# Pair 5 is turned by DMA too, and a small memset of GpSimd closes its queue

## The chip, the cores and the metric

The kernel runs on one core of a Trainium2 chip. The metric is device time in microseconds (us); the number compared is the median of repeated runs. PE is the matmul engine (PEld its weight loads), DVE is VectorE, ACT is ScalarE, POOL is GpSimd, SP is SyncE, which here only issues DMAs.

## The reference

2048 tokens of 512 numbers pass two residual layers. The first is a layer norm and a SwiGLU of one of four experts, chosen by the token's id; an expert uses one 512x512 context matrix as gate, up and down weight. The second is a layer norm and a linear layer with weights and activations rounded to int8.

```python
for e in range(4):                        # expert of a token: min(id // 6250, 3)
    g = silu(einsum('bsd,fd->bsf', ln(x), ctx[e]))
    u = einsum('bsd,fd->bsf', ln(x), ctx[e])
    y = einsum('bsf,df->bsd', g * u, ctx[e])     # kept where the token's expert is e
x = x + tanh(g_xattn) * y
xq, xs = int8(ln(x)); wq, ws = int8(weight)      # one scale per token, one per output
x = x + tanh(g_ffn) * ((xq @ wq.T) * xs * ws + bias)
```

## The kernel before

The tokens are sorted by expert and gathered in T = 16 tiles of 128. Neighbouring tiles share an expert but for three borders, so J = 19 pairs (tile, expert) cover the work; for each pair j PE computes `first_product(j)` (12 matmuls on fp16 high and low parts, into one of two halves of `ps_h`), ACT takes `silu(j)` of it into `sil`, and DVE multiplies it with the product itself (`gated(j)`, L1127). The result must be turned (transposed) and split into a high and a low fp16 part `a_t` before PE can do `second_product(j)`, which adds to `ps_y`; DVE adds that to the tile in `xg` (`first_residual`, L1084).

There are two ways to turn a pair. **By PE**: `turn_a(j)` (L675, four fp32 128x128 transposes into `ps_h`), then ACT copies the high part out of `ps_h` (`a_high`, L523) and DVE subtracts for the low part (`a_low`, L1140), both in step j + 1. **By DMA** (pairs in `A_DMA`): ACT copies `sil` into `a_nat` (`a_high`, L519) as soon as `gated(j)` is done, DVE subtracts (`a_low`, L1136), and SP issues two transposing DMAs of 128 KB, `a_t` from `a_nat` (L295), all in step j.

The loop over s = 0 to 18 is written out by hand for each engine, and each engine takes its own list in order. In step s PE does `turn_rounded(s-6)` (L767), `first_product(s)` (L708 to L710), `int8_product(s-6)` (L780), `second_product(s-1)` (L733, L734, L738), and `turn_a(s)` where pair s is turned by PE. The int8 layer of tile i trails: `x1_stats`, `x1_centre` (L529), `x1_amax`, `x1_rstd` (L380) and `rounded` (L375) in step i + 5; in step i + 6 ACT's `quantized(i)` (L543) makes `q`, which `int8_product(i)` waits for. In step 5 alone ACT also does `ffn_ints` (L547, two copies of the turned int8 weight) and `step_row` (L586), behind `silu(5)`. Behind those stand the statistics and high parts of later x tiles (L481, L486, L497, L475). SP issues in step s a store of the bias row to the output (steps 3 to 6, L283, 1 MB each), the transposing DMA of an x tile (L288), and those of the pair. POOL scatters finished rows to the output with indirect DMAs (L393, L397); the last three close its list. SP waits for the landed scatters (L299), and a barrier of all engines (L37) with one DRAIN per engine ends the program.

```python
A_DMA = range(6, 18)                                     # L233
# ACT, step s:
if 0 <= s - 1 and s - 1 not in A_DMA: a_high(s - 1)
if 0 <= s - 6 < T: x1_scaled(s - 6); quantized(s - 6)
...
silu(s)
if s in A_DMA: a_high(s)
if s == 5: ffn_ints(0); ffn_ints(1); ...
```

Of the kernel before, what the change touches and what calls it, by code (L numbers as in the profile page):

```python
# [5 lines left out]
def routed_swiglu_and_int8_ffn(nc, x, token_ids, ctx, g_xattn, g_ffn, ffn_weight, ffn_bias, out):  # L6
# [5 lines left out]
    f32, f16, bf16 = mybir.dt.float32, mybir.dt.float16, mybir.dt.bfloat16  # L12
# [3 lines left out]
    P = 128  # L16
# [20 lines left out]
    with es:  # L37
        def sb(name, shape, dt):
            return es.enter_context(nc.sbuf_tensor(name, shape, dt))
# [27 lines left out]
        tile_hot = sb("tile_hot", [P, T, C], f16)  # L67
        tile_tok = sb("tile_tok", [P, T, C], f16)
        row_of = sb("row_of", [P, T], i32)


        starts = sb("starts", [P, E + 1], f32)
# [157 lines left out]
            return wt[:, bass.ds(e0 + (part * K + j) * D + f, n)]  # L230


        A_DMA = range(6, 18)  # L233

        def pe_before(j):
            return j - len([i for i in A_DMA if i < j])

        def dma_before(j):
            return j - pe_before(j)

        def wait_a_low(eng, j):
            if j in A_DMA:
                eng.wait_ge(R["aln"], dma_before(j) + 1)
            else:
                eng.wait_ge(R["alo"], pe_before(j) + 1)

        def wait_a_turned(eng, j, part):
            n = dma_before(j)
            eng.wait_ge(a_turned[n % 4][part], 16 * (n // 4 + 1))
# [8 lines left out]
        def _(sp):  # L258
# [18 lines left out]
            for s in range(J):  # L277
# [7 lines left out]
                for t in normed_at(s - 1):  # L285
                    if t >= BY_DMA:
# [3 lines left out]
                          .then_inc(x_turned[(t - BY_DMA) % 4], 16)  # L290
                if s in A_DMA:
                    for part, done in enumerate((R["ahn"], R["aln"])):
# [9 lines left out]
        def _(gp):  # L302
# [84 lines left out]
            def scatter(i):  # L387
                rows = bass.IndirectOffsetOnAxis(ap=row_of[:, i:i + 1], axis=0)
                if i == 0:
                    gp.wait_ge(biased_out, 16 * len(BIAS_STEPS))  # L390
                if i < BY_DVE_LAST:
                    gp.wait_ge(R["o"], i + 1)
                    gp.indirect_dma_start(out_rows, rows, o_[i % 4], None, bounds_check=N - 1,  # L393
                                          compute_op=ALU.add).then_inc(scattered[i % 4], 16)
                else:
                    gp.wait_ge(o_dve, i - BY_DVE_LAST + 1)
                    gp.indirect_dma_start(out_rows, rows, o_[i % 4], None, bounds_check=N - 1,  # L397
                                          oob_is_err=False).then_inc(scattered[i % 4], 16)
# [38 lines left out]
            x1_rstd(L)  # L437
            for i in range(L - 2, T):
                scatter(i)

        @block.scalar
        def _(act):
# [70 lines left out]
            def a_high(j):  # L513
                b = j % 2
                if j in A_DMA:
                    act.wait_ge(R["a"], j + 1)
                    if j - 2 in A_DMA:
                        wait_a_turned(act, j - 2, 0)
                    act.activation(a_nat[b][:, 0, :], sil[b][:, :], ACT.Copy).then_inc(R["ahn"], 1)  # L519
                else:  # L520
                    act.wait_ge(R["aT"], pe_before(j) + 1)
                    after(act, R["y"], j - 1)
                    act.activation(a_t[b][:, 0, :], ps_h[:, b * D:(b + 1) * D], ACT.Copy).then_inc(R["ahi"], 1)  # L523
# [38 lines left out]
            for s in range(J):  # L562
                if 0 <= s - 1 and s - 1 not in A_DMA:
                    a_high(s - 1)
# [701 lines left out]
```

## Time and profile before

| | us |
|---|---|
| median of 3 runs | 157.58 (157.47 to 157.65) |
| profiled execution, its own time | 157.35 |
| its span, first to last instruction | 155.6 |
| PE busy | 145.5 (93%) |
| DVE busy | 122.0 (78%) |
| POOL busy | 111.7 (72%) |
| ACT busy | 101.3 (65%) |
| PE's share of the chain that ended last | 76% |
| mean granted TensorE clock | 0.992 of full speed |

The span is shorter than the execution's own time by what lies around the first and the last instruction, 1.75 us. Busy shares are means over an opening, sixteen alike steps and a tail. The chain that ended last follows the last instruction back to what released it, step by step.

### The profile page before, as it was taken

The numbers are of one execution on the slowest core, as the hardware profiler recorded it, in microseconds if no ns is written. First come the engines' busy times: TensorE is split into PE (matmuls) and PEld (weight loads), VectorE is DVE, ScalarE is ACT, GpSimd is POOL, SyncE is SP. The second block draws the span as 40 slices with busy tenths as digits, with TensorE's granted clock in tenths as the row PEclk, the third lists the DMA queues.
The fourth block names the chain that finished last, engine by engine and source line by source line (L and its number), as shares of the span: only waits on it lengthen the run. The fifth ranks groups of instructions, "written<-read, shape, count | busy, mean of one in ns | idle before, by whom it ended". The sixth has DMA issues, their size and how long they took to land.

```text
span 155.6 us, 2994 instructions
## 1 busy us (share of the span) xinstructions
PE 145.5 (93%) x799; PEld 76.7 (49%) x808; DVE 122.0 (78%) x262; ACT 101.3 (65%) x205; POOL 111.7 (72%) x139
## 2 busy tenths in 40 slices
PE   6998899999999999999999999999999999999930
PEld 2584475765355554444444444444444444457410
DVE  4858899896596668988898898988778787699860
ACT  6956799599954798879769777754544536424510
POOL 7055876777839634569999999959568598898661
PEclk9999999999999999999999999999999999999996
DMA  4997849674894763547797789967753827627032
GB/s 165 327 326 206 311 110 366 171 217 123 275 371 148 274 195 143 110 92 98 144 131 123 133 118 134 144 95 141 105 76 63 128 52 92 94 41 135 2 121 83
DMA packets 32303, 24.05 MB, mean 155 GB/s; under 512 B 24736, under 2 KB 24736, under 8 KB 32288
## 3 DMA queue, kind: packets, MB, share of 16 engines
q1 hardware_dynamic: 28816, 15.47, 36.7%
q0 software_dynamic: 3328, 8.39, 28.3%
q8 instruction: 7, 0.11, 0.3%
q14 instruction: 8, 0.07, 0.1%
q10 hardware_dynamic: 144, 0.01, 0.1%
HBM read 9.71 MB, written 8.39 MB: 116 GB/s over the span
## 4 chain that ended last, share of the span: by engine, by line
PE 76%; DVE 6%; ACT 6%; issue 4%; DMA 2%; POOL 2%; POOLq 1%; ACTq 0%; DVEq 0%
PE ps_ya L733 10%; PE ps_h L708 10%; PE ps_ya L738 9%; PE ps_h L709 9%; PE ps_ya L734 9%; PE ps_h L710 9%; PE ps_ya L780 7%; PE ps_x L627 4%; DMA xg<-in_x_dram,row_of 2%; PE ps_q L767 2%; PE ps_h L675 1%; ACT unread L481 1%; PE ps_x L675 1%; PE ps_u L655 1%; ACT unread L475 1%
## 5 line engine op out<-in xcount | busy, mean ns | idle before, releaser
L708 PE MATMUL ps_h<-wt,x_t 128*128 (+1 forms) x76 | 28.8, 379 | 0.3 <-DVE x_t L997 0.3
L709 PE MATMUL ps_h<-wt,x_t 128*128 (+1 forms) x76 | 28.8, 379 | 0.0
L710 PE MATMUL ps_h<-wt,x_t 128*128 (+1 forms) x76 | 28.8, 379 | 0.0
L733 PE MATMUL ps_ya<-wt,a_t 128*128 (+1 forms) x72 | 27.3, 379 | 0.3 <-DVE a_t L1140 0.3
L734 PE MATMUL ps_ya<-wt,a_t 128*128 (+1 forms) x72 | 27.3, 379 | 0.0
L393 POOL DMA_INDIRECT out_dram<-ctx_sb,row_of x12 | 22.2, 1847 | 2.2 <-issue 2.2
L332 POOL DMA_INDIRECT xg<-in_x_dram,row_of x16 | 16.0, 1003 | 9.6 <-DVE row_of L940 5.8
L1084 DVE SCALAR_TENSOR_TENSOR xg<-ps_ya,y_coef,xg 128x512 f32 (+1 forms) x18 | 13.5, 749 | 7.9 <-PE ps_ya L738 7.8
L738 PE MATMUL ps_ya<-wt,a_t 128*128 (+1 forms) x72 | 18.6, 379 | 0.0
L529 ACT ACTIVATE ctx_sb<-xg,mv 128x512 f32<-128x512 f32 x16 | 11.5, 720 | 10.6 <-DVE mv L1100 8.9
L380 POOL TENSOR_TENSOR rs<-ve,half 128x1 f32<-128x1 f32 x16 | 9.2, 577 | 11.9 <-ACT ve L533 11.9
L341 POOL TENSOR_TENSOR rs<-ve,half 128x1 f32<-128x1 f32 x16 | 11.6, 724 | 7.1 <-ACT ve L486 3.7
L1107 DVE TENSOR_REDUCE amax<-ctx_sb 128x1 f32<-128x512 f32 x16 | 11.0, 686 | 5.7 <-ACT ctx_sb L529 5.7
L350 POOL TENSOR_SCALAR xn<-xg,nm,rs 128x512 f32<-128x512 f32 x16 | 13.8, 862 | 2.0 <-POOL rs L341 0.4
L385 POOL TENSOR_TENSOR ctx_sb<-ctx_sb,xg 128x512 f32<-128x512 f32 x12 | 15.2, 1263 | 0.0
L519 ACT ACTIVATE a_nat<-sil 128x512 f16<-128x512 f32 x12 | 7.6, 630 | 10.7 <-DVE sil L1127 10.7
L543 ACT ACTIVATE q<-ps_q 128x512 bf16<-128x512 int16 x15 | 8.8, 587 | 8.5 <-PE ps_q L767 8.5
L780 PE MATMUL ps_ya<-ffn_t,q 128*128 128x512 bf16 x52 | 13.8, 379 | 0.5
L510 ACT ACTIVATE sil<-ps_h,inv_h_bits 128x512 f32<-128x512 f32 x17 | 11.6, 684 | 2.7 <-PE ps_h L710 1.9
L1127 DVE SCALAR_TENSOR_TENSOR sil<-ps_h,a_bits,sil 128x512 f32<-128x512 f32 x17 | 12.8, 751 | 0.0
L710 PEld LDWEIGHTS ps_h<-wt,x_t 128*128 (+1 forms) x76 | 7.4, 98 | 8.9
L1151 DVE SCALAR_TENSOR_TENSOR ctx_sb<-ps_ya,xs,step_row 128x512 f32<-128x512 f32 x15 | 11.2, 747 | 0.8 <-issue 0.6
(179 smaller groups left out, 305.0 us busy)
## 6 DMA issues: line engine op xcount, KB each, us to landing
out_dram<-bias_row SPq DMA_DIRECT2D x4, 1024.0 KB, 4.9
ctx_sb<-in_ctx_dram SPq DMA_DIRECT2D x3, 1024.0 KB, 7.9
ctx_sb<-in_ctx_dram SPq DMA_DIRECT2D x2, 512.0 KB, 3.9
ffn_sb<-in_L_ffn_weight_dram SPq DMA_DIRECT2D x1, 1024.0 KB, 5.7
a_t<-a_nat SPq DMA_TRANSPOSE x24, 2.5
xg<-in_x_dram,row_of POOLq DMA_INDIRECT x16, 3.7
bias_in<-in_L_ffn_bias_dram SPq DMA_DIRECT2D x1, 256.0 KB, 6.8
out_dram<-ctx_sb,row_of POOLq DMA_INDIRECT x16, 5.5
```

The source lines that it names most:

```text
L332: gp.indirect_dma_start(xg[:, t, :], None, x_rows, bass.IndirectOffsetOnAxis(ap=row_of[:, t:t + 1], axis=0))\
L350: gp.tensor_scalar(xn[t % 2][:, :], xg[:, t, :], nm1[:, t:t + 1], rs1[:, t:t + 1], ALU.add, ALU.mult).then_inc(R["xn"], 1)
L385: gp.tensor_tensor(o_[i % 4], yt[i % 2], xg[:, i, :], ALU.add).then_inc(R["o"], 1)
L393: gp.indirect_dma_start(out_rows, rows, o_[i % 4], None, bounds_check=N - 1, compute_op=ALU.add).then_inc(scattered[i % 4], 16)
L708: pe.matmul(to, x_hi, hi, start=(k == 0), stop=False)
L709: pe.matmul(to, x_lo, hi, start=False, stop=False)
L710: mm = pe.matmul(to, x_hi, lo, start=False, stop=(k == K - 1))
L733: pe.matmul(ps_y, a_hi, w_at(e0, 0, k, 0, D), start=(k == 0), stop=False)
L734: pe.matmul(ps_y, a_hi, w_at(e0, 1, k, 0, D), start=False, stop=False)
L738: mm = pe.matmul(ps_y, a_t[b][:, 1, k * P:(k + 1) * P], w_at(e0, 0, k, 0, D), start=False, stop=(k == K - 1))
L780: mm = pe.matmul(to, q_[i % 2][:, c * P:(c + 1) * P], ffn_t[:, c, cols], start=(c == 0), stop=(c == K - 1))
L1084: dve.scalar_tensor_tensor(out=row, in0=ps_y, scalar=y_coef[:, j:j + 1], in1=row, op0=ALU.mult, op1=ALU.add).then_inc(R["x1"], 1)
```

## The change

Pair 5 joins those whose gated product is turned by DMA: PE loses `turn_a(5)`, ACT and DVE make the parts from `sil` in step 5, SP issues two more transposing DMAs, and the counters that number the two kinds of pair follow by themselves. Apart from that, POOL writes one element per partition of a new tile, `closing`, behind its last scatter; nothing waits for it or reads it.

```diff
--- before.py
+++ after.py
@@ -67,6 +67,7 @@
         tile_hot = sb("tile_hot", [P, T, C], f16)
         tile_tok = sb("tile_tok", [P, T, C], f16)
         row_of = sb("row_of", [P, T], i32)
+        closing = sb("closing", [P, 1], f32)
 
 
         starts = sb("starts", [P, E + 1], f32)
@@ -230,7 +231,7 @@
             return wt[:, bass.ds(e0 + (part * K + j) * D + f, n)]
 
 
-        A_DMA = range(6, 18)
+        A_DMA = range(5, 18)
 
         def pe_before(j):
             return j - len([i for i in A_DMA if i < j])
@@ -437,6 +438,7 @@
             x1_rstd(L)
             for i in range(L - 2, T):
                 scatter(i)
+            gp.memset(closing[:, :], 0.0)
 
         @block.scalar
         def _(act):
```

ACT's list around step 5, before (`a_t<-ps_h` is `a_high(5)` of the PE way, `q<-ps_q` is `quantized(0)`):

```order
L510 ACTIVATE sil<-ps_h,inv_h_bits 128x512
L547 ACTIVATE ffn_t<-ps_u 128x1024 x2
L586 ACTIVATE step_row<-ps_ya,gates 128x512
L481 ACTIVATE unread,sq<-xg,nm 128x512
L486 ACTIVATE ve<-sq,eps 128x1
L497 ACTIVATE x_nat<-xn 128x512
L475 ACTIVATE unread,nm<-xg 128x512
L523 ACTIVATE a_t<-ps_h 128x512
L538 ACTIVATE xs<-m,rs 128x1
L543 ACTIVATE q<-ps_q 128x512
```

and with the change (line numbers are one or two higher from here on; `a_nat<-sil` is `a_high(5)` of the DMA way):

```order
L512 ACTIVATE sil<-ps_h,inv_h_bits 128x512
L521 ACTIVATE a_nat<-sil 128x512
L549 ACTIVATE ffn_t<-ps_u 128x1024 x2
L588 ACTIVATE step_row<-ps_ya,gates 128x512
L483 ACTIVATE unread,sq<-xg,nm 128x512
L488 ACTIVATE ve<-sq,eps 128x1
L499 ACTIVATE x_nat<-xn 128x512
L477 ACTIVATE unread,nm<-xg 128x512
L540 ACTIVATE xs<-m,rs 128x1
L545 ACTIVATE q<-ps_q 128x512
```

The copy of pair 5 left its place ahead of `xs` and `q` and now stands ahead of `ffn_t`, directly behind `sil`.

SP's list at steps 4 to 6, before (`out_dram<-bias_row` are the bias stores):

```order
L283 DMA out_dram<-bias_row 128x4x512
L288 DMA_TRANSPOSE x_t<-x_nat 128x8x128
L283 DMA out_dram<-bias_row 128x4x512
L288 DMA_TRANSPOSE x_t<-x_nat 128x8x128
L295 DMA_TRANSPOSE a_t<-a_nat 128x4x128 x2
```

and with the change:

```order
L284 DMA out_dram<-bias_row 128x4x512
L289 DMA_TRANSPOSE x_t<-x_nat 128x8x128
L296 DMA_TRANSPOSE a_t<-a_nat 128x4x128 x2
L284 DMA out_dram<-bias_row 128x4x512
L289 DMA_TRANSPOSE x_t<-x_nat 128x8x128
L296 DMA_TRANSPOSE a_t<-a_nat 128x4x128 x2
```

The two transposing DMAs of pair 5 are new, ahead of the last bias store and of the x tile behind it.

## Rows read from the trace of the kernel before

**Rows 1.** The page, busy time by engine: us (share of the span) xinstructions
```profile
PE 145.5 (93%) x799; PEld 76.7 (49%) x808; DVE 122.0 (78%) x262; ACT 101.3 (65%) x205; POOL 111.7 (72%) x139
```

**Rows 2.** Busy time of one stretch: us, then each engine, PEclk, DMA share, GB/s
```profile
58.00:138.00 80.00, 79.63 (x403) 37.76 (x407) 66.56 (x125) 51.68 (x117) 64.33 (x65) 1.00 0.68 112
```

**Rows 3.** The chain that ended last: start us, us, what; single steps
```profile
64.16 0.22 PE ps_q L767 x4
...
66.97 0.86 PE ps_ya L780 x4
...
133.09 0.22 PE ps_q L767 x4
```

**Rows 4.** Timeline of PE: start us, us, engine, line, operation [idle before]
```profile
57.29 0.60 PE L675 MATMUL ps_h<-ident,sil 128*128 128x128 f32 x4
57.73 0.39 PE L767 MATMUL ps_q<-ident_bf,ctx_sb 128*128 128x128 bf16 x4
...
60.33 0.38 PE L710 MATMUL ps_h<-wt,x_t 128*128 x1
60.76 0.81 PE L780 MATMUL ps_ya<-ffn_t,q 128*128 128x512 bf16 x3
61.41 0.38 PE L733 MATMUL ps_ya<-wt,a_t 128*128 x1
```

**Rows 5.** Timeline of ACT over steps 5 and 6
```profile
54.54 1.93 ACT L547 ACTIVATE ffn_t<-ps_u 128x1024 bf16<-128x1024 int16 x2
...
59.11 0.58 ACT L523 ACTIVATE a_t<-ps_h 128x512 f16<-128x512 f32 x1
59.59 0.28 ACT L538 ACTIVATE xs<-m,rs 128x1 f32<-128x1 f32 x1
59.77 0.58 ACT L543 ACTIVATE q<-ps_q 128x512 bf16<-128x512 int16 x1
...
62.78 0.63 ACT L519 ACTIVATE a_nat<-sil 128x512 f16<-128x512 f32 x1 [1.05 <-DVE sil L1127]
63.32 0.70 ACT L481 ACTIVATE unread<-xg,nm 128x512 bf16<-128x512 f32 x1
...
65.67 0.58 ACT L543 ACTIVATE q<-ps_q 128x512 bf16<-128x512 int16 x1
```

**Rows 6.** Timeline of DVE over steps 5 and 6
```profile
55.49 0.75 DVE L1127 SCALAR_TENSOR_TENSOR sil<-ps_h,a_bits,sil 128x512 f32<-128x512 f32 x1
57.60 0.75 DVE L1084 SCALAR_TENSOR_TENSOR xg<-ps_ya,y_coef,xg 128x512 f32 x1 [1.36 <-PE ps_ya L738]
```

**Rows 7.** Timeline of all engines near the end: q and its matmul
```profile
145.56 0.60 ACT L543 ACTIVATE q<-ps_q 128x512 bf16<-128x512 int16 x1 [0.29 <-PE ps_q L767]
...
146.21 0.55 PEld L780 LDWEIGHTS ps_ya<-ffn_t,q 128*128 128x128 bf16 x4 [0.53 <-ACT q L543]
```

**Rows 8.** Timeline of SP: the last bias store, the transposes of pair 6
```profile
55.91 0.58 SPq L283 DMA_DIRECT2D out_dram<-bias_row  x1
...
63.44 2.50 SPq L295 DMA_TRANSPOSE a_t<-a_nat  x2
```

**Rows 9.** DMA issues: out<-in, engine, count, KB each, us to landing
```profile
out_dram<-bias_row SPq DMA_DIRECT2D x4, 1024.0 KB, 4.9
...
a_t<-a_nat SPq DMA_TRANSPOSE x24, 2.5
...
out_dram<-ctx_sb,row_of POOLq DMA_INDIRECT x16, 5.5
```

**Rows 10.** Timeline of POOL: a scatter and the operation behind it
```profile
69.86 1.92 POOL L393 DMA_INDIRECT out_dram<-ctx_sb,row_of  x1 [0.27 <-issue]
71.34 1.05 POOL L341 TENSOR_TENSOR rs<-ve,half 128x1 f32<-128x1 f32 x1
```

**Rows 11.** Timeline of POOL: the last scatter
```profile
151.30 0.97 POOL L397 DMA_INDIRECT out_dram<-ctx_sb,row_of  x1 [0.66 <-issue]
```

**Rows 12.** Instructions of the closing barrier: duration ns min/median/max, first and last start
```profile
L37 POOLq DRAIN  x1: 4295/4295/4295, 151.1 to 151.1; - x1
...
L37 SPq DRAIN  x1: 13/13/13, 154.3 to 154.3; - x1
```

**Rows 13.** SP's waits for the landed scatters, same columns
```profile
L299 SPq EVENT_SEMAPHORE  x2: 17/22/28, 152.4 to 154.0; - x2
```

**Rows 14.** The opening barrier, same columns
```profile
L1253 POOLq DRAIN  x1: 173/173/173, 0.4 to 0.4; - x1
L1253 POOL MEMSET const-uint8-127<- x1: 101/101/101, 0.4 to 0.4; 128x1 uint8 x1
```

## The prediction

> **What bounds the kernel now.** I read the page's busy times first: PE is busy 93% of the span [rows 1]. A mean over stages can hide a stage with another limit, so next the busy times by stretch: from 58 to 138 us PE has 79.63 of 80 us [rows 2], and the chain that ended last runs through PE at a fixed pace there, from the turn of one rounded tile at 64.16 to that at 133.09, 11 steps of 6.27 us [rows 3]. So for these steps a microsecond taken from or put on PE's list is a microsecond of the span, and there is no idle time in which a late PE could catch up. Third, the timelines of PE, ACT and DVE around step 5, where the change sits [rows 4 to 6], and last the closing barrier, which belongs to none of these [rows 11 to 14].
>
> In the timelines the reader is to see one narrow place. `int8_product(0)` follows PE's last matmul of `first_product(6)`, which starts at 60.33; the row at 60.76 holds three of its four matmuls, and since the next operation follows at 61.41 (three times 0.216), the fourth is a missing record and PE started at 60.54, with no wait [rows 4]. What it needs, `q` of tile 0, is made by ACT from 59.77 to 60.35 [rows 5]. The spare time is under 0.2 us, and ACT's list is what sets it.
>
> **The change, pair 5, on PE.** `turn_a(5)` goes: four fp32 transposes, from 57.29 to the next operation at 57.73, 0.44 us [rows 4]. By PE's list alone that is the gain, whole, since PE has no idle time behind it.
>
> **On ACT.** ACT loses the copy of pair 5 out of `ps_h` (59.11 to the start of the next at 59.59, 0.48 us [rows 5]) and gets the copy into `a_nat`, 0.54 us by the same copy of pair 6 (62.78 to 63.32 [rows 5]). By size that is nothing. By place it is a lot: the new copy stands directly behind `silu(5)` and waits for `gated(5)`, which DVE works on from 55.49 to 56.24 [rows 6]; nothing ahead of that on DVE moves. Before, ACT began `ffn_ints` at 54.54 [rows 5]. Now it stands still until 56.24 + 0.04 = 56.28 (the 0.04 is the distance from the end of pair 6's product to its copy, an estimate from these rows of like kind), copies until 56.82, and only then takes `ffn_ints`: 56.82 - 54.54 = 2.28 us later. Behind it in the same queue stand `step_row`, the statistics and high part of x tiles, `xs` and `q`. From 54.54 to 60.35 ACT's rows follow each other without a wait, so the lateness passes through undiminished but for the lost copy: 2.28 - 0.48 = 1.80. `q` of tile 0 starts at 59.77 + 1.80 = 61.57.
>
> **Back on PE.** Near the end, where PE does wait for `q`, its weight load starts 0.65 us after `q` does (145.56 to 146.21 [rows 7]). So `int8_product(0)` starts at 61.57 + 0.65 = 62.22, where it stood at 60.54: **1.68 us later**. PE itself would be there at 60.54 - 0.44 = 60.10 and idles 2.1 us. The 0.44 is inside the wait and buys nothing.
>
> **Whether it passes on.** In the next step ACT's `q` of tile 1 (65.67, ending 0.58 later at 66.25 [rows 5]) was ready 0.7 us before its product at 66.97 [rows 3]; ACT is late by 1.80 and PE by 1.68, so 0.6 us of that is left and PE doesn't wait a second time. PE's full stretch up to 138 us carries the 1.68 to the tail. I take +1.7 for pair 5, with bounds of +1.3 (DVE and ACT a little quicker) and +2.1 (the 0.6 us of spare time gone after all).
>
> **What costs nothing.** DVE's subtraction for pair 5 moves from the PE form to the other; it now runs at about 56.9, in DVE's idle 1.36 us before 57.60 [rows 6]; without that cover it would be some 0.7 us on DVE. SP issues two DMAs more, 1.25 us each by the two of pair 6 (2.50 together); the last bias store, issued at 55.91 [rows 8], moves behind them to about 59.5. It lands some 5 us after its issue [rows 9], and the first scatter, which waits for all four stores, stood at 69.86 [rows 10]. Uncovered, if the store were 5 us later still, the scatter would wait, which POOL would feel and PE only two steps on. `a_t` of pair 5 lands 2.5 us after its issue at 56.9 and 58.2 [rows 9], so by 60.7, before `second_product(5)` wants it at 63.
>
> **The memset.** Here no row of before shows the operation at its place. What is there: the last scatter's row ends at 151.30 + 0.97 = 152.27 [rows 11]; POOL's DRAIN, issued behind it, ends at 151.1 + 4.3 = 155.4; SP, which waits for the landed data (passed at 154.0 [rows 13]), ends its own DRAIN at 154.3 [rows 12]. All others are done by then, and the span ends 0.2 us after POOL. So POOL's DRAIN alone holds the end for 155.4 - 154.3 = 1.1 us, and 1.1 is the most that a shorter DRAIN can give, as SP is late next. For a shorter one speaks the opening barrier: behind four memsets POOL's DRAIN is over 0.07 us after the last of them [rows 14]. Also, an ordinary operation issued behind a scatter is finished at 71.34 + 1.05 = 72.39, 0.6 us after that scatter's row ends and 3 us before its data would land (5.5 us after its issue, the median of the 16 scatters [rows 9, 10]): POOL does complete work while a scatter is in flight. Against it speaks that a DRAIN may wait for everything ever issued, the scatter's data too, and then a memset alters nothing, or adds its own 0.1 us [rows 14], at most the 0.6 us that the operation behind a scatter took. Bounds: -1.1 to +0.6. I take -1.1, as the nearest row of a DRAIN behind a memset is the opening one.
>
> The row of the scatter ends 1.7 us before SP sees the data. The Trainium skill, Perfetto Trace Analysis, section "DMA Instruction — SWDGE (GPSIMD)", says the same in general: such a row ends when the last descriptor is written, while the semaphore moves only once the data write is confirmed. By that, a DRAIN that waits for the whole DMA is out of a memset's reach, and the trace agrees so far that it ends after the landing.
>
> **The sum.** +1.68 - 1.1 = +0.6 us. Against the profiled execution's own time, span and 1.75 us around it, 157.35, that is 157.95; the median of the runs shown, 157.58, lies 0.23 above it, so I forecast **158.2**. A measurement of this kernel can tell about 0.2% (0.3 us) from no change.
>
> **Rivals.** *The memset doesn't shorten the DRAIN* (the change's second half doesn't do its work). For it: the DRAIN outlasts the landing by 1.4 us, so it may wait for more than POOL's own work. Then 157.58 + 1.68 = 159.3, up to 159.9 with the memset's bound. Chance 0.35.
>
> *ACT's delay doesn't reach PE*, the rival on the other side: `q` of tile 0 would have to be ready in time, so that PE keeps its 0.44 us. The place is `int8_product(0)`, the price 0.44 for, and the point from which it decides is ACT's lateness: PE's delay is that lateness less 0.12, so below 1.1 + 0.12 = 1.2 us the whole change turns to a gain, if the DRAIN is shorter. For it speaks only that PE is the busy engine and ACT had 35% idle; against it, that none of this idle lies between 54.54 and 60.35. With a short DRAIN 157.58 - 0.44 - 1.1 = 156.0; with the long one 157.1. Chances 0.08 and 0.03. The same page of the Trainium skill, section "Identifying the Most-Contended Engine", says to relieve the engine with the highest occupancy first; by that rule the change takes the right work from the right engine and comes out at this rival's time. The rows of ACT speak against it here.
>
> *ACT late and more besides*: PE stalls again in step 7 or 8 since DVE's `amax` and `gated(6)` follow ACT. With the long DRAIN that is above 159.9, with the short one 158.6 to 159. Chance 0.06, and it hardly changes the sign.
>
> **How the numbers follow.** Forecast 0.48 (its own range 157.9 to 158.5), the long DRAIN 0.35 (159.0 to 159.8), the gain 0.11, the rest 0.06. The range for 8 in 10 takes the first two: 157.8 to 159.7, leaving out the gain and the extremes. Faster by over 0.2%: 0.10. Within 0.2%: 0.05, where a smaller lateness of ACT and a shorter DRAIN cancel. Slower: 0.85.
>
> **What would show it.** In the trace with the change: ACT idle some 1.6 us ahead of `a_nat` of pair 5, `ffn_ints` 2.3 us later; a wait of about 2 us of PE's first int8 weight load for ACT's `q`; step pace 6.27 us after it and every later step 1.7 us later; at the end a MEMSET, POOL's DRAIN over before SP's, and the span ending some 0.2 us after SP's DRAIN. A first int8 product without a wait would refute the first half; a DRAIN of POOL that ends over 1 us after SP's would refute the second.

## The result, and the profile after

| | before | with the change |
|---|---|---|
| median, us | 157.55 (157.47 to 157.65, 4 runs) | 160.92 (160.72 to 161.11, 4 runs) |
| profiled execution, its own time | 157.35 | 161.09 |
| its span | 155.6 | 159.3 |
| mean granted TensorE clock | 0.992 | 0.977 |

The ratio is 1.0197, 95% interval 1.0172 to 1.0223: 3.4 us slower on the medians, 3.7 between the two profiled executions. The forecast was 158.2 with a range to 159.7. The loss is over five times the +0.6 us forecast, and the time lies outside the range.

The timeline of PE with the change, around step 6 (start us, us, engine, line, operation, idle time before):

```profile
60.22 0.38 PE L712 MATMUL ps_h<-wt,x_t 128*128 x1
62.84 1.03 PE L782 MATMUL ps_ya<-ffn_t,q 128*128 128x512 bf16 x3 [2.24 <-ACT q L545]
63.66 0.63 PE L735 MATMUL ps_ya<-wt,a_t 128*128 x1
64.09 0.63 PE L736 MATMUL ps_ya<-wt,a_t 128*128 x1
...
66.65 0.41 PE L736 MATMUL ps_ya<-wt,a_t 128*128 x1
66.90 1.03 PE L740 MATMUL ps_ya<-wt,a_t 128*128 x4
67.76 0.39 PE L769 MATMUL ps_q<-ident_bf,ctx_sb 128*128 128x128 bf16 x4
```

These rows answer to [rows 4]. The turned fp32 tiles of pair 5 are gone, and the int8 product waits for `q`. Its row says 2.24 us, but it holds three of four matmuls, so the first is a missing record and the product started about 62.62: a second profiled execution of the change (e6 below) has all four, from 62.62, behind 2.02 us of idle time.

```profile
62.62 1.37 PE L782 MATMUL ps_ya<-ffn_t,q 128*128 128x512 bf16 x4 [2.02 <-ACT q L545]
```

Counted as the prediction counts, from when PE could have started (60.22 + 0.21 = 60.43), the wait is 2.19 us. The rows of `second_product(5)` behind it start 0.43 us apart, not 0.22, up to 66.65. The rounded tile's turn of step 7 is at 67.76; before it was at 64.00.

The busy times by stretch show why (the columns are as in [rows 2]; PEclk is the third from the end):

```profile
61.00:62.00 1.00, 0.00 (x0) 0.00 (x0) 0.69 (x1) 1.00 (x5) 0.90 (x2) 1.00 0.99 389
62.00:63.00 1.00, 0.16 (x1) 0.22 (x3) 0.00 (x0) 1.00 (x3) 0.56 (x1) 1.00 1.00 373
63.00:64.00 1.00, 1.00 (x4) 0.36 (x3) 0.84 (x2) 0.85 (x3) 0.55 (x1) 0.64 1.00 297
64.00:65.00 1.00, 1.00 (x4) 0.36 (x3) 0.83 (x2) 0.10 (x1) 0.69 (x1) 0.50 1.13 215
...
66.00:67.00 1.00, 1.00 (x4) 0.38 (x3) 0.59 (x1) 0.97 (x5) 0.36 (x1) 0.65 0.25 49
67.00:68.00 1.00, 1.00 (x10) 0.53 (x8) 0.00 (x0) 0.87 (x4) 0.90 (x2) 1.00 0.42 82
```

From 60.6 to 62.6 PE stands idle; at about 63.3 the granted clock falls from 2.4 GHz to 1.2 GHz (0.64 in the slice from 63), and it is back at about 66.7. Before the change it read 1.00 from 58 to 138 us [rows 2].

The timeline of ACT, the answer to [rows 5]:

```profile
54.32 0.67 ACT L512 ACTIVATE sil<-ps_h,inv_h_bits 128x512 f32<-128x512 f32 x1
56.62 0.63 ACT L521 ACTIVATE a_nat<-sil 128x512 f16<-128x512 f32 x1 [1.64 <-DVE sil L1129]
57.16 1.92 ACT L549 ACTIVATE ffn_t<-ps_u 128x1024 bf16<-128x1024 int16 x2
58.97 0.69 ACT L588 ACTIVATE step_row<-ps_ya,gates 128x512 f32<-128x512 f32 x1
...
61.91 0.57 ACT L545 ACTIVATE q<-ps_q 128x512 bf16<-128x512 int16 x1
```

ACT idles 1.64 us ahead of pair 5's copy, and `ffn_ints` starts 2.62 us later than before; less the 0.33 us by which everything started later (below) that is 2.29, against 2.28 forecast. `q` starts at 61.91, and PE's weight load of the int8 product at 62.59, 0.68 us later.

The chain that ended last, as in [rows 3]:

```profile
9.24 4.18 DMA xg<-in_x_dram,row_of
...
67.92 0.22 PE ps_q L769 x4
...
136.86 0.22 PE ps_q L769 x4
```

From the turn of step 7 the pace is again 6.27 us a step: 68.94 us for the 11 steps, 68.93 before. So the whole loss is made by 68 us. And the closing barrier, as in [rows 12]; behind it the last two rows of POOL's timeline:

```profile
L37 POOLq DRAIN  x1: 4229/4229/4229, 154.9 to 154.9; - x1
...
L37 SPq DRAIN  x1: 13/13/13, 158.4 to 158.4; - x1
```

```profile
155.07 0.98 POOL L398 DMA_INDIRECT out_dram<-ctx_sb,row_of  x1 [0.67 <-issue]
156.03 0.13 POOL L441 MEMSET closing<- 128x1 f32 x1
```

The memset is there, and nothing of the barrier changed: the last scatter's row ends at 156.05, POOL's DRAIN at 159.1, 3.1 us later, as before (152.27 and 155.4 [rows 11, 12]).

The first gather landed at 9.24 + 4.18 = 13.42; the same row of the kernel before gives 9.29 + 3.81 = 13.10.

The account between the two profiled executions, at the turn of step 7 (64.00 to 67.76, +3.76): 0.33 us was there at 53 us already, where the first of the int8 weight's turns stood at 52.90 before and stands at 53.23; the rest, 3.43 us, is PE's wait and the slow stretch behind it. The experiments part these two.

### The profile page after: what moved, and what is told of

Its sections match the earlier page's. It is cut to its first block, busy times and chain, and to the rows that moved or that the text cites. A ratio compares the mean times of both kernels' runs of the same rounds, so it can differ in the third digit from the quotient of the medians.

```text
span 159.3 us, 2992 instructions
## 1 busy us (share of the span) xinstructions
PE 146.5 (92%) x795; PEld 76.5 (48%) x804; DVE 121.9 (76%) x262; ACT 101.7 (64%) x205; POOL 112.2 (70%) x140
## 4 chain that ended last, share of the span: by engine, by line
PE 61%; DVE 11%; ACT 9%; issue 6%; POOL 6%; DMA 3%; POOLq 1%; DVEq 1%; ACTq 0%
PE ps_ya L735 8%; PE ps_ya L736 8%; PE ps_h L710 8%; PE ps_ya L740 8%; PE ps_h L711 8%; PE ps_h L712 8%; PE ps_ya L782 7%; DMA xg<-in_x_dram,row_of 3%; POOL ffn_round L408 2%; ACT unread L477 2%; ACT unread L483 2%; PE ps_x L629 2%; PE ps_q L769 2%; DVE ffn_max L1171 1%; DVE amax L1109 1%
## 5 line engine op out<-in xcount | busy, mean ns | idle before, releaser
L735 PE MATMUL ps_ya<-wt,a_t 128*128 (+1 forms) x72 | 28.3, 393 | 0.3 <-DVE a_t L1142 0.3
L736 PE MATMUL ps_ya<-wt,a_t 128*128 (+1 forms) x72 | 28.1, 390 | 0.0
L740 PE MATMUL ps_ya<-wt,a_t 128*128 (+1 forms) x72 | 18.6, 379 | 0.0
L521 ACT ACTIVATE a_nat<-sil 128x512 f16<-128x512 f32 x13 | 8.2, 630 | 12.2 <-DVE sil L1129 12.2
L735 PEld LDWEIGHTS ps_ya<-wt,a_t 128*128 128x128 f16 x72 | 7.2, 100 | 9.6 <-DVE a_t L1142 1.2
```

The lines of the kernel that those rows point to most:

```text
L735: pe.matmul(ps_y, a_hi, w_at(e0, 0, k, 0, D), start=(k == 0), stop=False)
L736: pe.matmul(ps_y, a_hi, w_at(e0, 1, k, 0, D), start=False, stop=False)
L740: mm = pe.matmul(ps_y, a_t[b][:, 1, k * P:(k + 1) * P], w_at(e0, 0, k, 0, D), start=False, stop=(k == K - 1))
```

## The experiments

Each kernel was timed beside the kernel before on its chip; medians in us, ratios with their 95% intervals.

**The memset alone** (e1): the change without its other half.

```diff
-        A_DMA = range(5, 18)
+        A_DMA = range(6, 18)
```

> Only the memset behind the last scatter; pair 5 is turned by PE as before. Theory (from the trace with the change, where GpSimd's DRAIN still ends 3.1 us after the last scatter's row): the memset hides beside the DRAIN, 157.5 within 0.2 us, DRAIN of about 4.3 us, span end unchanged. Rival: the memset costs or gives on its own, 0.3 us or more either way; the forecast of the prediction was 156.5.

157.47 against 157.56, ratio 0.9992 (0.9978 to 1.0007). The DRAIN takes 4.2 us from 151.3, and the memset is free and useless. The forecast's gain of 1.1 us isn't there.

**Pair 5 alone** (e2): the change without its memset.

```diff
-            gp.memset(closing[:, :], 0.0)
```

> Pair 5 by DMA without the memset. Theory: all of the loss is here, 160.9 within 0.3 us, with PE's wait of 2.2 us for q of tile 0 and TensorE's clock at 1.2 GHz for about 3.4 us behind it. Rival (the memset has a part): 160.5 or less.

159.42, ratio 1.0109 (1.0091 to 1.0127): below what the theory allowed, and in the rival's range. Its timeline of PE:

```profile
62.55 0.81 PE L781 MATMUL ps_ya<-ffn_t,q 128*128 128x512 bf16 x3 [2.23 <-ACT q L544]
63.20 0.38 PE L734 MATMUL ps_ya<-wt,a_t 128*128 x1
63.41 0.38 PE L735 MATMUL ps_ya<-wt,a_t 128*128 x1
...
65.79 0.39 PE L768 MATMUL ps_q<-ident_bf,ctx_sb 128*128 128x128 bf16 x4
```

The wait is the same (2.23 us by a row that again lacks a matmul), but the matmuls behind it run at 0.22 us and the clock read 1.00 from 58 to 72 us. The turn of step 7 is at 65.79 instead of 64.00: +1.79, of which 0.04 is a later start (52.94 against 52.90 for the weight's turn). That is 1.75 us for ACT's late `q`, forecast at 1.68. Against this kernel the change takes 1.68 us more from the start of `q` to the turn (61.91 to 67.76, 5.85, against 61.62 to 65.79, 4.17), all of it in the slow stretch. 3.4 us at half the clock would lose 1.7 us, an estimate from the clock's rows above, which agrees.

**The wait filled, without the memset** (e3).

```diff
+                if s == 6:
+                    keep_warm(8)
                 if 0 <= s - 6 < T:
                     int8_product(s - 6)
```

> As the kernel with pair 5 by DMA without the memset, and PE does 8 matmuls (1.7 us) on ps_x, which nothing reads then, in the wait ahead of int8_product(0); ACT is as late as there. Theory (the loss is a wait of 1.7 us net and a fall of the clock that costs as much again): the granted clock stays at 2.4 GHz, 159.2 to 159.4. Rival (the slow second product comes from something else, such as DMA traffic of the moved transposes): about 160.9 still, with second_product(5) at 0.43 us a matmul.

159.13 (159.0 to 160.69), ratio 1.0125 (1.0085 to 1.0165). As the kernel it was made from had no fall of the clock to lose, this tells nothing for or against the theory; it was the wrong base. The run of 160.69 had a mean granted clock of 0.996, so it isn't a fall of the clock; what made it slow is open.

**Pair 5's copy later in ACT's list** (e4), without the memset.

```diff
-                if s in A_DMA:
+                if s in A_DMA and s > 5:
                     a_high(s)
                 if s == 5:
                     ffn_ints(0)
                     ffn_ints(1)
...
                     act.activation(step_row[:, :], ps_acc, ACT.Copy, scale=gates[:, 4:5]).then_inc(step_ready, 1)
+                    a_high(5)
```

> Pair 5 by DMA without the memset, with its copy into a_nat behind ffn_ints and step_row in ACT's list instead of ahead of them. Theory (the loss is the blocked queue of ACT, nothing of the DMA way itself): ACT is late by under 0.1 us, PE gets int8_product(0) with little or no wait and keeps the 0.44 us of turn_a(5), less at most 0.3 for q: 157.1 to 157.5. Rival (second_product(5) waits for the later transposing DMAs, or the DMAs slow others): PE waits ahead of L735, 157.8 or more.

158.60, ratio 1.006 (1.0045 to 1.0075). The main stall is gone: PE still waits for `q` (0.49 us by a row that lacks one matmul, so some 0.27), and the product starts 0.43 us after PE could have started it, which eats the 0.44 us of `turn_a(5)`. But the time was above what the theory allowed. The waits of PE's weight loads and matmuls from 55 to 140 us (who waited for whom: us in total, times, longest) name two more:

```profile
PEld ps_q L769 <- POOL ctx_sb L376: 0.9, 1, 0.9
...
PEld ps_ya L740 <- DMA a_t<-a_nat: 0.7, 1, 0.7
...
PE ps_ya L782 <- ACT q L544: 0.5, 1, 0.5
PE ps_q L769 <- POOL ctx_sb L376: 0.4, 1, 0.4
```

Transposes of `a_t` land late, and once the rounded tile of POOL does. Between the turn of step 7 and that of step 18 1.15 us more went by than before (64.24 to 134.32, 70.08, against 68.93).

**The change and pair 5 alone, again, on one chip** (e6, e5).

> The whole change once more, beside the kernel with pair 5 alone, on one chip. The whole change had measured 160.92 with the clock down to 1.2 GHz for 3.4 us behind PE's wait, pair 5 alone 159.42 with the same wait of 2.2 us and no fall. Theory (whether the clock falls behind a wait of this length is chance of when the wait lies, not a matter of the memset, which comes 90 us later): both kernels show either time, 159.4 or 161.0, in some runs. Rival (the memset does it): this one 160.9 in all runs, the other 159.4 in all.

> Pair 5 alone once more, beside the whole change on the same chip. Theory as there: 159.4 or 161.0 from run to run. Rival: 159.4 in all runs.

161.03 (160.05 to 161.38), ratio 1.0191 (1.0156 to 1.0226), and 159.27 (159.02 to 159.77), ratio 1.0104 (1.0077 to 1.0131). Over both measurements the change measured 160.05 to 161.38 in 8 runs, pair 5 alone 159.02 to 159.77 in 8. This looked like the rival, a part of the memset. One run of the change speaks against it: that of 160.05 had a mean granted clock of 0.995, where the seven others had 0.976 to 0.978, so the clock didn't fall in it. Pair 5 alone read 0.987 to 0.996 in all 8. Both traces of the change share another thing: the first gather lands at 13.4 us, in the kernels with pair 5 alone at 13.12 (e2) and 13.23 (e5), so that all later work is 0.2 to 0.3 us later.

**Shifts in time** (e11, e12): more warming matmuls ahead of `first_product(0)`, in pair 5 alone and in the whole change.

```diff
-            keep_warm(5, ps_h[:, D:2 * D])
+            keep_warm(8, ps_h[:, D:2 * D])     # e12: keep_warm(13, ...)
```

> Pair 5 alone (159.3 in 8 runs, no fall of the clock), with 3 more warming matmuls of 0.22 us ahead of first_product(0), of which 0.3 us at most were idle before, so all later work is 0.3 to 0.4 us later, where the whole change has it. Theory (the clock's fall depends on where PE's wait lies in time; in both traces of the change everything from 18 us on is 0.3 us later than here): the clock falls as in the change, 161.2 to 161.5. Rival (the 0.3 us has nothing to do with it): 159.6.

> The whole change (161.0 in 8 runs, with the clock's fall), with 8 more warming matmuls ahead of first_product(0), all later work 1.4 to 1.7 us later. Theory (as for the other shifted kernel): the fall is gone or is there in a part of the runs; without it 161.0 - 1.7 + 1.5 = 160.8, and PE's matmuls behind its wait run at 0.22 us each. Rival (position plays no part): the fall stays, 162.5.

Pair 5 alone, shifted: 159.63, 159.05, 161.02, 159.29, ratio 1.0134 (1.0088 to 1.018). The mean granted clock was 0.976 in the run of 161.02 and 0.988 to 0.993 in the others: one fall, without any memset. The whole change, shifted: 161.03, 162.08, 162.12, 160.42, ratio 1.0245 (1.0203 to 1.0288), with mean clocks of 0.986, 0.976, 0.977 and 0.988: two falls. The profiled one is that of 161.03; its rows show the wait and no fall:

```profile
64.16 0.81 PE L782 MATMUL ps_ya<-ffn_t,q 128*128 128x512 bf16 x3 [2.24 <-ACT q L545]
64.80 0.38 PE L735 MATMUL ps_ya<-wt,a_t 128*128 x1
65.02 0.38 PE L736 MATMUL ps_ya<-wt,a_t 128*128 x1
```

The same program, memset and all, has a wait as long that doesn't bring the clock down, and its runs lie 1 to 1.7 us apart. The turn of step 7 is at 67.39 there, the int8 weight's first turn at 54.54: less the later start of 1.64 us, step 7 is 1.75 us late, as in e2.

So the memset is neither needed for the fall nor enough for it. Whether it changes how often the clock falls isn't shown: with the memset it fell in 9 of 12 runs, without it in 1 of 12. That the exact moment of the wait decides is only argued, and the shifts support it weakly: e11's theory expected the fall and got it in one run of four, the three others took the rival's time of about 159.6; e12's expectation was of a fall gone or rarer, and it came in two of four.

**The wait filled, in the whole change** (e13): the edit of e3 on the change itself.

> The whole change (161.0, clock down for 3.4 us behind PE's wait), and PE does 8 matmuls (1.7 us) on ps_x, which nothing reads then, in that wait. Theory (the idle PE brings the clock down, where it lies in time deciding): no fall in any run, 159.1 to 159.6. Rival (something else in the change brings the slow stretch, the added DMA traffic for one): 160.8 to 161.2 in most runs.

159.03 (158.93 to 159.19), ratio 1.0078 (1.006 to 1.0095), the clock at 1.00 from 62 to 68 us:

```profile
60.12 1.89 PE L629 MATMUL ps_x<-warm,minus_ones 128*128 128x512 bf16 x8
62.28 1.02 PE L782 MATMUL ps_ya<-ffn_t,q 128*128 128x512 bf16 x4 [0.27 <-ACT q L545]
63.14 0.38 PE L735 MATMUL ps_ya<-wt,a_t 128*128 x1
...
65.73 0.39 PE L769 MATMUL ps_q<-ident_bf,ctx_sb 128*128 128x128 bf16 x4
```

With the same late `q` and the same DMA traffic, eight useless matmuls give 1.9 us back (160.92 to 159.03), of which some 0.3 can be this kernel's earlier start (the weight's first turn at 52.91, in the change at 53.23). The mean granted clock was 0.991 or 0.992 in all four runs.

By itself this could be one more shift in time. All runs together leave less room: a mean granted clock of 0.978 or lower came in 10 of the 24 runs with the unfilled wait (the change, e2, e5, e6, e11, e12) and in none of the 85 others of the experiments, 8 with the wait filled and 77 of kernels without it, of which the lowest read 0.981. The long wait is needed for the fall; what else decides it stays open.

**The bias store ahead of pair 5's transposes** (e7), on top of e4.

```diff
-                if s in BIAS_STEPS:
-                    n = s - BIAS_STEPS[0]
+                for n in {3: [0], 4: [1], 5: [2, 3]}.get(s, []):
```

> As the kernel with pair 5's copy behind step_row in ACT's list (158.60), and SP issues the last bias store in step 5, ahead of the two transposes of pair 5 instead of behind them. Theory (the 1.0 us that that kernel still lost comes of the bias store being 4.5 us later and in the way of transposes and scatters): 157.2 to 157.7. Rival (the two added transposes, or POOL and the scatters being near their limit once PE is early, do it): 158.3 to 158.9.

157.54 (157.19 to 159.33, 12 runs), ratio 1.0009 (0.9985 to 1.0034). The median is as expected, but four of the 12 runs lie at 158.07 to 159.33, in or near the range of the rival; why these do isn't known. The profiled execution (157.26) has no wait of PE for POOL, and the 11 steps take 68.94 us again (63.87 to 132.81). The 1 MB store that used to stand at 55.91 [rows 8] stood at 60.40 in e4, right ahead of the transposes of an x tile and of pair 6. SP's timeline in e4:

```profile
60.40 0.57 SPq L284 DMA_DIRECT2D out_dram<-bias_row  x1
61.03 2.02 SPq L289 DMA_TRANSPOSE x_t<-x_nat  x1
63.72 2.91 SPq L296 DMA_TRANSPOSE a_t<-a_nat  x2
```

The x tile's transpose took 2.02 us to issue there and 1.23 in e7; the two of pair 6 took 2.91, and 2.50 both in e7 and before. That the order of store and transposes makes the difference is shown for the medians; that the store crowds them out on the DMA engines is only argued from these rows.

**The bias store early, alone** (e16): the same edit on the kernel before.

> The kernel before with the last bias store issued in step 5 instead of 6, and nothing else. Theory (in the kernel before the store's place is harmless, and moving it forward mends only what pair 5's transposes in front of it do): 157.5 within 0.2. Rival (the store helps anywhere): 157.2 or less.

157.64, ratio 0.9999 (0.9985 to 1.0012). The place of the store matters only with pair 5's transposes ahead of it.

**`x_sum` behind `q`** (e10), on top of e7.

```diff
-                    if t > 6:
+                    if t > 6 and s != 5:
                         x_sum(t)
...
                     quantized(s - 6)
+                    if s == 6:
+                        x_sum(10)
```

> As the kernel with pair 5's copy behind step_row and the last bias store early (157.54), and x_sum of tile 10 stands behind q of tile 0 in ACT's list instead of ahead of it. Theory (what was left of the gain of 0.44 us is PE's wait for q of tile 0, whose place ACT's list sets): PE doesn't wait there, 157.0 to 157.3 in most runs. Rival (the gain is lost to POOL and the scatters further on): 157.5 still.

158.24, ratio 1.0047 (1.0027 to 1.0068): a miss. PE doesn't wait for `q` any more, but it waits for POOL's rounded tiles:

```profile
PEld ps_q L770 <- POOL ctx_sb L375: 1.4, 3, 0.7
...
PE ps_q L770 <- POOL ctx_sb L375: 0.2, 1, 0.2
```

POOL's power operation behind a scatter (L341) took 1.36 to 1.58 us in the first steps against 1.05 to 1.09 before. POOL is full there, and a slower operation of it reaches PE. Why it was slower wasn't found.

**The mended change** (e14): e7 with the memset.

> The whole change with its memset, and with the two mended places: pair 5's copy behind step_row in ACT's list, the last bias store ahead of pair 5's transposes in SP's. Theory (the memset costs nothing, the loss is all of ACT's and SP's order): as without the memset, 157.3 to 157.7. Rival (the memset or closing has a part in the loss): 158 or more.

157.44 (157.1 to 158.15, 12 runs), ratio 0.9986 (0.9973 to 0.9999). The whole change in another order is no slower than the kernel before; the 0.14% that it gains is less than what a measurement can tell from no change. In its trace PE still waits 0.26 us for `q`, and `int8_product(0)` starts 7.64 us after the int8 weight's first turn (52.70 to 60.34), as before (52.90 to 60.54): all of the 0.44 us is gone by there.

**What the DRAIN waits for** (e8, e9, e15), all with pair 5 by PE. e8 waits for the landed scatters ahead of the memset, e15 does the same without a memset, e9 has a long memset in its place.

```diff
+            for b in range(4):
+                gp.wait_ge(scattered[b], 16 * (T // 4))
             gp.memset(closing[:, :], 0.0)     # not in e15; e9, without the wait: gp.memset(iota_lane[:, :, :], 0.0)
```

> Pair 5 by PE as before; POOL waits until the last scatters have landed, and then does the memset. Theory (GpSimd's DRAIN runs 3.1 us beyond the last scatter's row whatever stands behind it, since it waits for something of the scatter that is over about 1.4 us after the landing): same end, 157.4 to 157.8. Rival (a DRAIN behind an ordinary operation is short, and the memset only stood too early): the DRAIN ends near 154.3, 156.5.

> Pair 5 by PE as before; the memset behind the last scatter is of 2048 elements per partition instead of one, some 1 to 2 us by GpSimd's rows for 128 to 512 elements. Theory (GpSimd's DRAIN ends about 3 us after GpSimd's last operation, whichever it is; behind the wait for the landing it ended 2.7 us after the memset): the DRAIN ends 1 to 2 us later than 155.4 and the time is 158.5 to 159.5. Rival (the DRAIN is tied to the last scatter and only lay late because of the landing): the memset is free, 157.5.

> Pair 5 by PE as before, no memset; POOL waits until the last scatters have landed and then ends. Theory (GpSimd's DRAIN is over some 3 us after GpSimd's last operation, here the last scatter): the DRAIN ends near 155.4 as before, 157.5. Rival (the DRAIN takes 2.7 us from wherever it begins once a scatter has been issued): it ends near 156.7, 158.8.

158.97 (ratio 1.0079, 1.006 to 1.0098), 159.18 (1.0096, 1.0072 to 1.012, two runs) and 159.45 (1.0116, 1.0095 to 1.0137). The DRAINs of e8, e9 and e15:

```profile
L37 POOLq DRAIN  x1: 2792/2792/2792, 153.9 to 153.9; - x1
L37 SPq DRAIN  x1: 13/13/13, 154.0 to 154.0; - x1
```

```profile
L37 POOLq DRAIN  x1: 5663/5663/5663, 151.6 to 151.6; - x1
```

```profile
L37 SPq DRAIN  x1: 13/13/13, 154.4 to 154.4; - x1
L37 POOLq DRAIN  x1: 2673/2673/2673, 154.4 to 154.4; - x1
```

In e15 POOL's DRAIN is issued at 154.4, with the scatters landed and nothing ahead of it, and lasts 2.7 us; SP's beside it lasts 13 ns. In e8 it ends 2.7 us after the memset's row, in e9 2.7 us after the long one (152.74 + 1.83 = 154.57; 151.6 + 5.66 = 157.3). So the DRAIN of POOL lasts some 2.7 to 3.1 us counted from the moment when it is issued and POOL has nothing left to do, whether a scatter, a short or a long memset or only a wait stood ahead of it; the landing doesn't enter. e15's rival was right (an end near 156.7 said, 157.1 measured) and the theory, which counted from the last operation, fell. What the DRAIN does in that time, and why the opening one took 0.17 us [rows 14], stays open.

## Why the prediction was wrong

**What bounds the kernel**: right. PE's pace carried the loss to the end within 0.01 us over 11 steps, and no later step gave anything back.

**Pair 5 on ACT and PE**: right, in mechanism and in size. ACT's idle time was 1.64 us (about 1.6 said), the wait of PE 2.19 us as the prediction counts it (2.1 said), the lateness 1.75 us (1.68 said). The spare time of `q` in step 7 was read too large: 66.97 is the chain's time for the product, and PE's own timeline has it at 66.81, so 0.56 us and not 0.7 were there, and 0.44 of them left. In step 7 PE didn't wait again, so the rival of a second stall fell, and the rival on the other side, ACT's delay not reaching PE, fell with it.

**The missing step: TensorE's clock.** The term for pair 5 held the wait and nothing for the speed of the matmuls behind it; "+1.7, with bounds of +1.3 and +2.1" was a bound on the wait alone. Behind the wait the clock fell to 1.2 GHz until 66.7 us, and the end of the int8 product and `second_product(5)` took 1.68 us more, as much as the wait. The profile of before showed such a fall once, in the tail, where PE's last matmul is over by 149.2 and the granted clock reads 0.59 in the slice from 153 to 154 us. I made no rival of it, as nothing in the middle of the kernel showed one. A case of "the clock falls too", at the price of the slow stretch's half, belonged among the rivals. Without the fall the time is that of pair 5 alone, 159.3 to 159.4, which is the time of the rival with the long DRAIN (159.3). The one unshifted run of the change without a fall took 160.05.

**The memset**: wrong. The term of -1.1 us in the sum rested on the opening DRAIN behind memsets as the nearest row; measured alone it is -0.1 us (157.47 against 157.56), nothing that can be told from zero. The rival "the memset doesn't shorten the DRAIN" held, with its 0.35; its reason, that the DRAIN waits for the scatter's landing, fell too, with e15. The landing at 154.0 is 1.7 us behind the scatter's row, as said, and agrees with what the Trainium skill, Perfetto Trace Analysis, section "DMA Instruction — SWDGE (GPSIMD)", says of such rows; it just isn't what the DRAIN is about.

**What costs nothing**: half right. In the change itself no wait for POOL or SP shows. But the last bias store, costed at nothing because it lands before the first scatter, is not free where PE is early: e4 lost 1.0 us on the medians with it and e7 nothing. The cover that was named, time until the first scatter, was the wrong one; the store is in the way of the transposes.

**The sum**: 157.35 + 1.75 (wait) + 1.68 (clock) + 0.0 (memset) = 160.78, and 0.33 of a later start in this execution give 161.11; its own time is 161.09. That it closes is no proof of its own, as 1.75 and 1.68 are differences read from the same traces; that the two parts are real rests on e2 and e12, which have the wait without the fall. That 0.33 isn't a cost of the change: e13, which is the change up to step 6, had its first gather landed at 13.12, and e10, without the memset, at 13.39.

The Trainium skill's rule that was set beside the faster rival (Perfetto Trace Analysis, "Identifying the Most-Contended Engine") says to relieve the busiest engine. Here that gained nothing: with ACT's list as it was the stall took over, and with the order mended (e14) all of the 0.44 us was still lost by the start of `int8_product(0)`, where PE waits for `q`.

## What to carry to other kernels

Before an operation is moved ahead in an engine's list, look at what it waits for and at everything behind it: a copy of 0.54 us cost 1.75 because it waited at the head of a queue; behind `ffn_ints` and `step_row`, with SP's store ahead of the transposes, it cost nothing, and gained nothing. A wait put on a busy PE can have a second price, the clock, as large as the wait, in some executions and not in others: give it a case of its own, read the granted clock of every run, and if the wait can't be removed, fill it with matmuls.

## What the hardware showed that was not expected

Behind a wait of PE of 2.0 us by its row (e6) the granted clock went from 2.4 to 1.2 GHz for 3.4 us (63.3 to 66.7 in the change), and behind an equal wait in other executions (2.00 us in e5, and e2 and e12) it didn't. The price, 1.68 us, was as large as that of the wait itself.

POOL's closing DRAIN took 2.67 us with all scatters landed and nothing ahead of it, SP's 13 ns at the same moment.

The place of one 1 MB store in SP's list, behind or ahead of two transposes, made some 0.8 us by the two ratios (1.006 in e4, 1.0009 in e7, in different measurements, each against the kernel before beside it), and in the kernel before its place made nothing (e16).
